# A graph-attention layer on one core: all loads of the adjacency matrix on SyncE's DMA queue

## What was changed

SyncE issues all four quadrants of a slot, behind the same wait as before, and ScalarE none. The buffers, their number, the sizes of the DMAs and their number are unchanged, and so is the semaphore count that a mask waits for. The loads of x stay divided over three queues.

```diff
             for s in range(SLOTS):
                 if s >= AR:
                     sp.wait_ge(mask_ready, s - AR + 1)
-                load_adj(nc.sync, s, range(2))
+                load_adj(nc.sync, s, range(Q))
             sp.wait_ge(o_out, 16 * Q * NG)
...
-            def load_next(s):
-
-                if s < SLOTS:
-                    if s >= AR:
-                        act.wait_ge(mask_ready, s - AR + 1)
-                    load_adj(nc.scalar, s, range(2, Q))
-
             def mask(s):
...
                 nc.scalar.activation(words, bits, ACT.Relu, scale=MASK_SCALE).then_inc(mask_ready, 1)
-                load_next(s + AR - 1)
...
                 nc.scalar.copy(xt[:, t % XT, :], tr[t % TR]).then_inc(xt_ready, 1)
-                if t % K == K - 1 and t // K < AR - 1:
-                    load_next(t // K)
```

## What the kernel has to compute

```python
Wh = x @ W                                   # x: (8192, 128), W: (128, 128)
e_src = Wh @ a[:128]
e_dst = Wh @ a[128:]
e = leaky_relu(e_src[:, None] + e_dst[None, :], 0.2)
mask = (adj > 0) | eye(8192)
e = where(mask, e, -9e15)
h = softmax(e, axis=1) @ Wh
out = layernorm(x + h, axis=-1)
```

## Baseline

| | |
|---|---|
| median of 3 runs | 974.71 us (974.47 to 975.26) |
| the profiled execution, its own time | 976.06 us |
| its span in the profile | 974.3 us |
| PE busy | 925.7 us, 95% |
| DVE busy | 844.6 us, 87% |
| ACT busy | 506.9 us, 52% |
| moved by DMA | 281.14 MB, mean 289 GB/s |
| share of PE in the chain that ended last | 91% |

### One profiled run, no edit

How to read it: one execution, slowest core, us unless ns; L and a number is a source line. 1 busy time by engine, 2 the same in 40 slices (tenths; PEclk the granted TensorE clock), 3 DMA queues, 4 the chain that set the end, 5 groups by cost and what they waited for, 6 DMA issues and landing times.

```text
span 974.3 us, 7089 instructions
## 1 busy us (share of the span) xinstructions
PE 925.7 (95%) x2380; PEld 430.2 (44%) x2380; DVE 844.6 (87%) x936; ACT 506.9 (52%) x238; POOL 54.5 (6%) x73
## 2 busy tenths in 40 slices
PE   2859999999999999999999999999999999999992
PEld 2823444444444444444444444444444444444441
DVE  1589989999888998889988998889988999889982
ACT  1565554547455465627554575545645565554501
POOL 2082000000000000000000000000000000000000
PEclk9979999999999999999999999999999999999997
DMA  9999999999999999999999999999999999999300
GB/s 234 239 316 351 348 347 325 318 279 310 335 327 296 262 352 307 333 291 255 353 334 321 263 318 331 330 289 279 342 317 320 279 290 339 310 298 280 101 0 25
DMA packets 275690, 281.14 MB, mean 289 GB/s; under 512 B 9648, under 2 KB 271920, under 8 KB 275648
## 3 DMA queue, kind: packets, MB, share of 16 engines
q1 hardware_dynamic: 136448, 136.33, 50.1%
q10 hardware_dynamic: 136240, 135.35, 50.1%
q0 software_dynamic: 2960, 8.95, 2.7%
HBM read 276.37 MB, written 4.23 MB: 288 GB/s over the span
## 4 chain that ended last, share of the span: by engine, by line
PE 91%; DVE 3%; DMA 3%; issue 2%; ACT 1%; POOL 0%; POOLq 0%; ACTq 0%; DVEq 0%
PE acc L728 44%; PE acc L732 44%; DMA adj_sb<-in_adj_dram 2%; DVE pt L512 2%; PE turned L746 1%; DMA x_sb<-in_x_dram 1%; PE turned L684 0%; ACT mask_sb L357 0%; PE turned L694 0%; DVE mask_t L491 0%; DVE mask_t L484 0%; ACT o_sb L398 0%; DVE y L530 0%; PE acc L694 0%; DVE stats L538 0%
## 5 line engine op out<-in xcount | busy, mean ns | idle before, releaser
L512 DVE SCALAR_TENSOR_TENSOR pt<-rho,q,mask_t 128x1024 f32<-128x1024 f32 x512 | 641.9, 1284 | 72.9 <-PE acc L732 71.9
L357 ACT ACTIVATE mask_sb<-adj_sb 128x4096 uint8<-128x4096 int32 x128 | 458.8, 3612 | 367.2 <-DVE mask_t L484 332.4
L728 PE MATMUL acc<-pt,whv 128*128 128x512 f32 x1024 | 524.9, 594 | 11.5 <-DVE pt L512 11.3
L732 PE MATMUL acc<-pt,whv 128*128 128x512 f32 x1024 | 523.5, 593 | 0.0
L728 PEld LDWEIGHTS acc<-pt,whv 128*128 128x128 f32 x1024 | 193.3, 190 | 256.7 <-issue 240.8
L732 PEld LDWEIGHTS acc<-pt,whv 128*128 128x128 f32 x1024 | 194.9, 190 | 245.5 <-issue 245.5
L484 DVE STREAM_TRANSPOSE mask_t<-mask_sb 128x1024 uint32<-128x1024 uint32 x128 | 158.2, 1236 | 5.7 <-ACT mask_sb L357 5.7
L323 POOL DMA_DIRECT2D out_dram<-o_sb x32 | 17.1, 539 | 596.4 <-ACT o_sb L398 596.2
L398 ACT ACTIVATE o_sb<-y,shift,rstd 128x128 f32<-128x128 f32 x64 | 25.5, 479 | 7.0 <-issue 5.6
L385 ACT COPY ht<-acc 128x512 f32<-128x512 f32 x8 | 4.7, 583 | 46.9 <-PE acc L728 37.5
L303 POOL TENSOR_TENSOR whv<-whv,v 128x512 f32<-128x512 f32 x16 | 25.7, 1644 | 7.2 <-issue 7.2
(11 more groups left out here) (57 smaller groups left out, 85.0 us busy)
## 6 DMA issues: line engine op xcount, KB each, us to landing
adj_sb<-in_adj_dram SPq DMA_DIRECT2D x256, 512.0 KB, 13.2
adj_sb<-in_adj_dram ACTq DMA_DIRECT2D x256, 512.0 KB, 13.6
out_dram<-o_sb POOLq DMA_DIRECT2D x32, 128.0 KB, 5.6
rho<-rho_dram POOLq DMA_DIRECT2D x7, 512.0 KB, 7.4
x_sb<-in_x_dram SPq DMA_DIRECT2D x16, 128.0 KB, 6.2
x_sb<-in_x_dram POOLq DMA_DIRECT2D x8, 128.0 KB, 8.8
x_sb<-in_x_dram ACTq DMA_DIRECT2D x8, 128.0 KB, 6.5
w_sb<-in_L_gnn_W_dram ACTq DMA_DIRECT2D x1, 64.0 KB, 2.8
```

Source lines behind the costliest of these rows:

```text
L357: nc.scalar.activation(words, bits, ACT.Relu, scale=MASK_SCALE).then_inc(mask_ready, 1)
L512: nc.vector.scalar_tensor_tensor(out=pt[:, n % PR, :], in0=rho[:, g % 2, :], scalar=q[:, t:t + 1], in1=mask_bytes[w % MT][:, :, k], op0=AL ...
L728: first = nc.tensor.matmul(acc[g % 2][:, 0, :], whv[:, t, 0:D], pt[:, n % PR, 0:HF], start=t == 0, stop=t == RT - 1)
L732: nc.tensor.matmul(acc[g % 2][:, 1, :], whv[:, t, 0:D], pt[:, n % PR, HF:GR], start=t == 0, stop=t == RT - 1).then_inc(pt_used, 1)
```

## Measured

Slower: a run takes 37.3% more time than it did.

| | before | after |
|---|---|---|
| median | 974.88 us (974.47 to 975.26, 4 runs) | 1337.51 us (1335.54 to 1344.15, 4 runs) |
| ratio | 1 | 1.3727 (95% interval 1.3689 to 1.3765) |
| profiled execution, its span | 974.3 us | 1333.8 us |
| PE busy | 925.7 us | 1042.3 us |
| bytes moved, mean rate | 281.14 MB, 289 GB/s | 281.14 MB, 211 GB/s |

The kernel is 37% slower with the same bytes, the same number of loads and 7089 instructions in both. From its page after the change: busy tenths of TensorE, its granted clock, the DMA share and rate in 40 slices, then the queues, the chain, and three groups.

What follows compares the result with a forecast made beforehand. The prediction took loading through one queue at 200 GB/s as the bound: 11 us start + 1,342 us for adj + 18 us + 19 us end, about 1,390 us; it forecast 1,388 us, range 1,340 to 1,430.

Steps and rivals of the forecast that it cites:

- Which bound: In the main loop: one queue carries less than the 309 GB/s TensorE wants, so loading becomes the bound instead of TensorE.
- Why one queue is slow: Loads of adj: a queue by itself carries 200 GB/s, read from stretches with one queue under way at 203, 200 and 196.
- The size of the rate: All of adj, 512 loads or 268.4 MB, through SyncE's queue at 200 GB/s: 1,342 us.
- The end: Behind the loads: a mask of 3.6 us, a transpose and eight source tiles, about 18 us, then 19 us.
- TensorE's clock in the pauses: In each pair of loads: the clock may fall to 0.50, hidden behind 21 us of loads against 13.7 us of work.
- ScalarE freed of issuing: On ScalarE, no longer issuing 256 loads: worth nothing, since it mostly waits for VectorE.
- The way to the other side: Low rate from both queues' start-up; one queue carries over 309 GB/s, TensorE stays the bound, about 975 us; within 0.2%: 0.03.

## Review

### Why the time rose by 37%, and where the prediction missed

The main cause: with all loads of adj in one queue, each into one quadrant of 32 partitions, only one half of the partitions is written at a time for most of the run, and that carries about 217 GB/s, where the loop wants 309. The number of queues is not the limit. With one queue and every load spread over all 128 partitions the kernel took 973.86 us at up to 354 GB/s (975.34 before the change, on the same chip). The reads from the main memory were the same in that run, so they are not the limit either. With two queues that both went through both halves the kernel took 1106.96 us and moved 218 GB/s at 34 to 38 us with both busy, where the kernel before moved 349. That both then stood in one half is inferred, as the trace names no partition. The Trainium skill, on its page SBUF — State Buffer, section Door 1: The DMA port swizzle, puts partitions 0 to 31, and 0 to 63 as well, on 8 of 16 ports, with a limit of about 218 GB/s for either; the 217 GB/s here agree, and so does the doubling of halves that gave the rate back.

Point by point:

- **Which bound.** The prediction said that the lone queue falls below the rate that TensorE wants and that loading becomes the bound. Right: masks waited 751.9 us for loads, and TensorE had its pauses in between.
- **Why one queue is slow.** The prediction took the rate as a property of a queue by itself. That named the wrong thing, and it was luck that it led to the right side: one queue with another shape of load stayed at 973.86 us. The stretches it read, 203 and 200 GB/s with one queue busy, were stretches with one half written, as the quadrants in the load statements show. No row before the change separates the two readings; the run with loads over all partitions does.
- **The size of the rate, the step that failed.** The prediction took 200 GB/s for all of adj, 1,342 us (its terms add up to 1,390, and it forecast 1,388). Measured: from about 11 us to 1,286.9 us, 1,276 us or 210 GB/s. Two things stand behind the 66 us. First, the rate was too low: with nothing beside it the queue moved 217 GB/s at 48 to 52 us and 4.29 MB in 20 us, about 215 GB/s, at 600 to 620 us, by which adj would take about 1,250 us (an estimate). The 200 came from a queue that never left its half (SyncE had quadrants 0 and 1 only, ScalarE 2 and 3 only), while the changed queue takes 0, 1, 2, 3 in turn and changes half twice a slot. That the order moves the rate is shown: with the loads grouped so that the half changes once a slot the kernel took 1392.65 us, and with a change after every load 1228.3 us. How much of the step from 200 to 215 the order makes was not measured by itself. Second, the prediction let nothing but the first loads of x share the time with adj. A 512 KB load of `rho` by GpSimd beside it brought the queue down to 3.82 MB in 20 us (680 to 700 us), and GpSimd's loads of x to 0.39 MB in 6 us (20 to 26 us); the 26 us between 1,250 and 1,276 are about what such loads and the stores took, and they hid part of the first error. What was left of it, 66 us, put the result of 1337.51 us below the range of 1,340 to 1,430.
- **The end.** The prediction had 18 us from the last load to the last product, and 19 us behind it. Measured: 1286.9 to about 1314.6, 28 us, and 19 us. VectorE turns the masks of a pair of slots only when both are there, and the first of them after the first source tile of the slot before, so the numerators of 11 source tiles instead of 8 stood behind the last mask, three more at 1.7 us of TensorE, and the clock averaged 0.59 of full speed at 1293 to 1297 us, after the pause. This error, 10 us, went against that of the rate and hid part of it too: 11 + 1,276 + 28 + 19 = 1,334 us, the profiled span.
- **TensorE's clock in the pauses.** Expected to hide behind the loads, and it did, but for the end: it fell to 0.50 at 620 to 624 us, TensorE was busy 1042.3 us instead of 925.7 us, and the DMA share was 1.12 there as over 600 to 800 us.
- **ScalarE freed of issuing.** Expected to be worth nothing. With ScalarE just as free and the loads spread over all partitions, the kernel took 973.86 us against 975.34 before, one run each.
- **The way to the other side.** The prediction named one: the low rate came from the start-up of both queues, one queue carries over 309 GB/s, and the time is about 975 us. One queue can carry that, 348 GB/s with loads over all partitions and 973.86 us, but the low rate did not come from the start-up: single quadrants kept one queue at 213 to 229 GB/s until the last loads.

What stays open is the drift. A lone queue into single quadrants mostly ran at 200 to 220 GB/s, but at 268 from 200 to 400 us with the quadrants loaded in the order 0, 2, 1, 3, and at 322 from 900 to 1,000 us with runs of 2 KB, without any change in the loads. If the DMA engines drift apart in their rings until some write one half while others write the other, such rates would follow; that is argued, not shown. The semaphore events of the traces show the drift itself: after the change the 64 completions of a slot (four loads on 16 engines) spread over a median of 9.9 us at 200 to 400 us and of 15.4 us at 1,000 to 1,200 us. But the rate was 221 GB/s in the first stretch and 218 in the second, so drift alone does not raise it. So the effect of the order is known here in whole times, not as a constant for each change of half.

### What to carry to other kernels

Before moving loads between queues, look at which partitions each queue writes at the same time, not at how many queues there are: one stream of loads into single quadrants of 32 partitions mostly got 200 to 220 GB/s here, and 350 GB/s came with loads over all 128 partitions or with two streams in different halves. Where a layout forces quadrant loads, keep one stream in each half, or at least let consecutive loads of one queue change half. When the rate of a stretch is taken over to another kernel, compare the destinations and the order of its loads too; and read GB/s, not the DMA share, which was full at 217 and at 350.

### What the runs showed of the hardware that was not expected

- The time of a DMA issue on SyncE's sequencer was no cost of its own here: a median of 2,320 ns for loads into quadrants, and 509 ns for loads of the same size and number of runs over all partitions. A chain that showed 93% of issuing was one of back pressure.
- The Trainium skill, on its page DMA: Bandwidth & Descriptors, section Rules for kernel authors, says that two transfers to disjoint partition halves serialize. Measured here: two queues into different halves moved 349 GB/s at 34 to 38 us and one queue into quadrants 217, so in this kernel they did not, and the measurement decides. The same section's rule that spreading DMAs over issuing engines does not help bandwidth agrees with the one-queue run at 348 GB/s, as long as each load covers both halves.
- Doubling the run from 1 KB to 2 KB left the rate of one half where it was for 600 us, at 217 to 232 GB/s.
